# Moving the interpolation weights of 20 sampling units among four engines in a fused attention and expert kernel

### Which function is being tuned?

```python
# B=64, Q=256 queries, S2=120 context rows, D=256, H=16 heads, NK=5 points, HD=16
q    = layernorm(x);  K, V = ctx @ Wk.T + bk, ctx @ Wv.T + bv;  Qp = q @ Wq.T + bq
off  = Qp @ Woff.T + boff                          # one offset per query, head and point
loc  = mod(ref_point + off + query_index, S2 - 1)
ix   = loc / (S2 - 1) * S2 - 0.5                   # fractional row
x0   = floor(ix); dx = ix - x0
sk   = 0.5 * ((1 - dx) * K[x0] + dx * K[x0 + 1])   # rows outside the context count as 0
sv   = 0.5 * ((1 - dx) * V[x0] + dx * V[x0 + 1])
attn = softmax(sum(Qp * sk) / sqrt(HD))            # over the 5 points
x    = x + concat_heads(sum(attn * sv)) @ Wo.T + bo
h    = layernorm(x);  r = softmax(h @ W_router.T + b_router)
x    = x + sum over the two largest r_e of r_e * (h @ W_e.T + b_e)
```

### What does the change do?

The 20 units are divided three ways. Five (points of one head group) are still spread by TensorE and clipped by VectorE, where it was 8. Five are fetched by DMA and clipped by GpSimd in one `tensor_scalar` with a maximum and a minimum, both per partition. Ten are fetched and clipped by ScalarE in two instructions, where it was 12. So 15 units per batch element are fetched instead of 12. The positions are shifted by half the context (`MIDDLE`), and one more row of differences supplies a constant that the new clip needs. The new clip's four buffers take the place of memory that the setup uses, so the first fetches into them wait for the setup's steps. Four pairs instead of 7 leave PSUM through VectorE, multiplied; six instead of 3 are copied by ScalarE and multiplied by GpSimd. The order tables are replaced whole (of `DIFFER`, the exceptions for single batch elements, nothing is shown), and three waits are added on VectorE.

```diff
@@ -46,20 +48,23 @@
 HALF = H // 2
 POS = H * NK
 ROWS = HALF * NK
-DIRECT = (1, 3, 7, 9, 11, 15, 17, 19)
-RAMPED = tuple(u for u in range(UNITS) if u not in DIRECT)
-ND, NR = len(DIRECT), len(RAMPED)
+DIRECT = (3, 7, 11, 15, 19)
+CLAMPED = (1, 5, 9, 13, 17)
+RAMPED = tuple(u for u in range(UNITS) if u not in DIRECT and u not in CLAMPED)
+FETCHED = tuple(u for u in range(UNITS) if u not in DIRECT)
+ND, NC, NR, NX = len(DIRECT), len(CLAMPED), len(RAMPED), len(FETCHED)
 DROWS = GH * ND
-RUNS = ((3, 0, 1, 5), (1, 0, 2, 3), (1, 1, 2, 2), (0, 0, 1, 5), (2, 0, 1, 5))
+RUNS = tuple((g, 0, 1, NK) for g in (3, 1, 0, 2))
 ROW_UNITS = [HG * (k + step * n) + g for g, k, step, count in RUNS for n in range(count)]
 SPREAD = GH * ND
 ONE = 3 * SPREAD
 REP = P // H
 QR = Q // REP
 CD = 2
-CR = 6
+CR = 7
+CC = 4
 VB = 4
-FUSED = (0, 1, 3, 4, 6, 7, 9)
+FUSED = (1, 3, 6, 8)
 PLAIN = tuple(m for m in range(PAIRS) if m not in FUSED)
 NF, NP = len(FUSED), len(PLAIN)
 XB = 3
...
-    s = c[:, C_ROW:C_ROW + 9]
+    s = c[:, C_ROW:C_ROW + 11]
     s[:, R_SCALE] = np.float32(S2 / (S2 - 1))
-    s[:, R_SHIFT] = -0.5
+    s[:, R_SHIFT] = -0.5 - MIDDLE
     s[:, R_ONE] = row == ONE
     s[:, R_LESS] = -1
     s[:, R_POW] = -0.5
     s[:, R_EPS] = EPS
-    s[:, R_RAMP] = row
+    s[:, R_RAMP] = np.where(row == S2 + 1, OUTSIDE, row - MIDDLE)
+    s[:, R_LOW] = np.where(row == S2 + 1, 1, row - 1 - MIDDLE)
+    s[:, R_HIGH] = np.where(row == S2 + 1, 1, row - MIDDLE)
     s[:, R_KEYS] = row % 32 < HD
     s[:, R_VALUES] = row % 32 >= HD
...
-        spread[ONE, s, :S2 + 1] = 1 - np.arange(S2 + 1)
+        spread[ONE, s, :S2 + 1] = MIDDLE + 1 - np.arange(S2 + 1)
...
@@ -144,218 +151,214 @@
 PLAN = {
...
-    "spread": (1.75, 3, 5.75, 7.5, 11, 13.5, 14, 19.5), "bound": (0, 0.5, 5.5, 8.5, 9.5, 11.75, 19, 19.5),
-    "fetch": (1.75, 2.5, 3.5, 5.5, 7, 8.25, 10.25, 11.75, 11.75, 12.5, 13.5, 21.75),
-    "relu": (1, 1.75, 3.5, 5.25, 5.25, 8, 9.5, 11.25, 12.75, 15.5, 17.25, 18),
-    "cap": (2, 4.75, 4.75, 7.25, 8, 9.25, 10.75, 12, 16.75, 17.75, 19.25, 19.5),
-    "gather": (3.25, 7, 9, 10.75, 11.25, 14.25, 14.5, 17.25, 19.75, 21.5), "gather_out": (8.25, 17.5, 20.25),
...
+    "gather": (2.25, 5.25, 6.5, 8, 12.75, 16.25, 17.75, 18.5, 20, 21.25),
+    "gather_out": (6.75, 11, 16.75, 17.25, 20.75, 24.5), "times_q": (6.25, 18.5, 19.25, 23.5, 24.25, 25.25),
...
+    "key_out": (5.25, 10.5, 18, 21), "spread": (3.25, 5, 7.75, 12.75, 16.25), "bound": (0.25, 3.25, 12.5, 14.5, 18.25),
+    "fetch": (-8, -6.25, -5.25, -2.5, -1.75, -1.75, -1.75, -1.25, 2.25, 5.25, 6.75, 7.25, 10.75, 12, 13.25),
+    "relu": (-3.25, -0.5, 7.25, 8.75, 9.75, 10.25, 10.75, 16, 16, 18),
+    "cap": (-1.25, 7, 7.25, 9.5, 10.75, 13, 17, 18.25, 18.25, 19.75), "clamp": (2.5, 3.75, 10.75, 14, 18),
...
         first_use = sb("first_use", [P, 1])
 
 
-        room = sb("room", [P, 3 * DC * D + 2 * DC * POS + 2 * D + S_ALL])
+        room = sb("room", [P, CC * GH * Q])
+        clip_c = room[:, 0:CC * GH * Q].rearrange("p (c n) -> p c n", c=CC)
...
@@ -583,19 +588,29 @@
         router_loads = [(flat(wr_sb[:, :, :]), wr), (flat(br_sb[:, :, :]), br)]
         nS, nV = len(S_JOBS), len(V_JOBS)
 
+        def kind_of(u):
+
+            return (DIRECT, clip_d, CD) if u in DIRECT else (CLAMPED, clip_c, CC) if u in CLAMPED else (RAMPED, clip_r, CR)
+
         def place(b, u):
 
-            return ND * b.n + DIRECT.index(u) if u in DIRECT else NR * b.n + RAMPED.index(u)
+            kind = kind_of(u)[0]
+            return len(kind) * b.n + kind.index(u)
 
         def clip_of(b, u):
 
-            return clip_d[:, place(b, u) % CD, :] if u in DIRECT else clip_r[:, place(b, u) % CR, :]
+            _, buffers, count = kind_of(u)
+            return buffers[:, place(b, u) % count, :]
+
+        def landing(b, u):
+
+            return fetched_c[place(b, u) % CC] if u in CLAMPED else fetched_r[place(b, u) % CR]
 
         def clip_free(eng, b, u):
 
-            kind, buffers = (DIRECT, CD) if u in DIRECT else (RAMPED, CR)
-            if place(b, u) >= buffers:
-                before, which = divmod(place(b, u) - buffers, len(kind))
+            kind, _, count = kind_of(u)
+            if place(b, u) >= count:
+                before, which = divmod(place(b, u) - count, len(kind))
                 eng.wait_ge(gather_full, UNITS * before + kind[which] + 1)
 
...
             def fetch(b, u):
 
-                if u == RAMPED[0]:
+                if b.n == 0 and u in CLAMPED[:CC]:
+                    sp.wait_ge(setup_mm, 3)
+                    sp.wait_ge(wq_split, 2)
+                    sp.wait_ge(setup_v, 7)
+                    sp.wait_ge(pos_begun, 2)
+                if u == FETCHED[0]:
                     sp.wait_ge(ix_stored[b.par], 16 * (b.pair + 1))
                 clip_free(sp, b, u)
-                sp.dma_start(clip_of(b, u), bass.AP(units_ix.tensor, (b.par * NR + (ROW_UNITS.index(u) - ND)) * GH * Q, [[0, P], [1, GH * Q]])
-                             ).then_inc(fetched[place(b, u) % CR], 16)
+                sp.dma_start(clip_of(b, u), bass.AP(units_ix.tensor, (b.par * NX + (ROW_UNITS.index(u) - ND)) * GH * Q, [[0, P], [1, GH * Q]])
+                             ).then_inc(landing(b, u), 16)
 
             def head_weights(b):
 
@@ -736,7 +756,7 @@
                 for b, _ in due("store_ix", s):
                     store_ix(b)
                 for b, n in due("fetch", s):
-                    fetch(b, RAMPED[n])
+                    fetch(b, FETCHED[n])
                 for b, _ in due("positions", s):
                     positions(b)
...
@@ -798,6 +818,12 @@
                 nc.gpsimd.tensor_tensor(flat(mx_lo[:, :, :]), flat(mx_t[:, :, :]), flat(upper[:, :, :]), ALU.subtract
                                         ).then_inc(mx_lo_done, 1)
 
+            def clamp(b, u):
+
+                pool.wait_ge(landing(b, u), 16 * (place(b, u) // CC + 1))
+                nc.gpsimd.tensor_scalar(clip_of(b, u), clip_of(b, u), rowc(R_LOW), rowc(R_HIGH), ALU.max, ALU.min
+                                        ).then_inc(clamp_done, 1)
+
             def times_q(b, n):
 
                 m = PLAIN[n]
@@ -846,6 +872,8 @@
                     setup_experts(n)
                 for b, _ in due("norm", s):
                     norm(b)
+                for b, n in due("clamp", s):
+                    clamp(b, CLAMPED[n])
                 for b, n in due("times_q", s):
                     times_q(b, n)
...
             def relu(b, u):
 
-                act.wait_ge(fetched[place(b, u) % CR], 16 * (place(b, u) // CR + 1))
+                act.wait_ge(landing(b, u), 16 * (place(b, u) // CR + 1))
                 nc.scalar.activation(clip_of(b, u), clip_of(b, u), ACT.Relu, bias=rowc(R_RAMP), scale=-1.0
                                      ).then_inc(relu_done, 1)
...
@@ -1074,11 +1102,13 @@
                 dve.wait_ge(stats_done, QT * (b.n + 1))
                 if b.has(1):
                     dve.wait_ge(rstd_done, b.n)
+                    dve.wait_ge(xn_done, b.n)
                 nc.vector.tensor_copy(seen[:, :], stats[:, 0, 0:1])
                 for t in range(QT):
                     nc.vector.bn_aggr(moments[:, t, :], stats[:, t, :]).then_inc(moments_done, 1)
 
             def norm_apply(b):
+                dve.wait_ge(moments_done, QT * (b.n + 1))
                 dve.wait_ge(rstd_done, b.n + 1)
                 if b.has(1):
                     dve.wait_ge(xn_t_full, b.n)
...
             def moe_apply(b):
+                dve.wait_ge(m_moments_done, QT * (b.n + 1))
                 dve.wait_ge(m_rstd_done, b.n + 1)
...
                 if u in DIRECT:
                     pe.wait_ge(bound_done, place(b, u) + 1)
                 else:
-                    pe.wait_ge(cap_done, place(b, u) + 1)
+                    pe.wait_ge(clamp_done if u in CLAMPED else cap_done, place(b, u) + 1)
```

More of the change, by code:

```diff
@@ L39 @@
 UPPER = 0xFFFFF000
+MIDDLE = S2 // 2
+OUTSIDE = 1000
 LEFT = -NK // 2
@@ L91, in constants @@
             c[r - 1, C_DIFF + r] = -0.5
+    c[:S2, C_DIFF + S2 + 1] = 0.5
     row = np.arange(P)
@@ L158 @@
[L158 to L167, removed]
@@ L179 @@
[L179 to L189, removed]
@@ L190 @@
[L190 to L195, removed]
@@ new lines @@
+    2: {
+        "norm_stats": -41.5, "norm": -56.75, "norm_apply": -32.75, "xn_t_out": -23.5, "xn_split": -13.5,
+        "xn_lower": -22, "offsets": -12, "position_start": -13.25, "position_turns": -13.25, "position_modulo": -12.25,
+        "position_below": -10, "position_wrap": -10, "position": -12, "position_hi": -11.75, "position_rest": -6.5,
+        "position_mid": -10.25, "position_low": -5.25, "context": -52.25, "context_out": -21,
+        "keys_values": (-10.75, -9.75), "differences": -6.75, "queries": (-5.5, -4), "queries_out": (-3.75, -2.5),
+        "gather": (0.75, 1.75, 3.5, 6.5, 9.5, 13.75, 14, 18.5, 20.5, 21.5),
+        "gather_out": (4.75, 7.25, 10.25, 14.75, 17.5, 22), "times_q": (4.25, 18.5, 20, 21.5, 23.75, 25.5),
```

(93 more changed lines are left out.)

266 lines of the change are left out of this document (98 added, 168 removed).

### What does the profiler show before the change?

One profiled execution on the slowest core, in us unless ns is written; L12 is line 12 of the kernel. 1 busy time (PEld: TensorE's weight loads), 2 busy tenths in 40 slices (PEclk: granted clock), 3 DMA queues, 4 the chain that ended last, 5 costly groups with the idle time before them and its releaser, 6 DMA issues.

```text
span 424.9 us, 10239 instructions; the slowest of 8 cores (414.2 to 424.9 us)
## 1 busy us (share of the span) xinstructions
PE 351.9 (83%) x3056; PEld 221.8 (52%) x3056; DVE 326.7 (77%) x717; ACT 276.2 (65%) x384; POOL 202.5 (48%) x189
## 2 busy tenths in 40 slices
PE   2234776986878799999999899999999898888795
PEld 2122342542435456565657576665666565666563
DVE  2185485586889689999998898889888888988553
ACT  0124999899998667959968769878789562211110
POOL 2033412402773177549443683595338546656413
PEclk9978797998999799999999999999999999998979
DMA  6947587676783935664465644680756400101000
GB/s 177 287 174 221 163 267 212 191 251 200 194 248 87 301 101 179 176 225 140 136 187 178 198 148 112 231 278 19 205 164 249 145 19 2 37 2 49 3 25 25
DMA packets 29247, 65.93 MB, mean 155 GB/s; under 512 B 6802, under 2 KB 15794, under 8 KB 28938
## 3 DMA queue, kind: packets, MB, share of 16 engines
q1 hardware_dynamic: 28383, 65.26, 49.9%
q10 hardware_dynamic: 811, 0.02, 0.1%
HBM read 61.41 MB, written 2.49 MB: 150 GB/s over the span
## 4 chain that ended last, share of the span: by engine, by line
PE 56%; DVE 15%; issue 12%; ACT 7%; DMA 5%; SPq 1%; ACTq 1%; POOL 1%; DVEq 1%; POOLq 0%
PE expert_ps L1698 15%; PE gather_ps L1536 12%; PE spread_ps L1517 5%; PE misc L1558 3%; PE misc L1591 3%; DMA boff_sb<-in_boff_col 3%; DVE clip_d L1068 3%; PE misc L1634 3%; PE expert_ps L1693 3%; PE spread_ps L1698 3%; ACT clip_r L890 2%; PE misc L1577 2%; ACT clip_r L896 2%; PE misc L1650 2%; DVE prod_v L1216 2%
## 5 line engine op out<-in xcount | busy, mean ns | idle before, releaser
L890 ACT ACTIVATE clip_r<-clip_r,cons 128x1024 f32<-128x1024 f32 x96 | 108.5, 1144 | 5.5 <-DMA clip_r<-units_ix 5.5
L896 ACT ACTIVATE clip_r<-clip_r 128x1024 f32<-128x1024 f32 x96 | 98.5, 1051 | 1.4
L816 POOL TENSOR_TENSOR sum_v<-sum_v,prod_v 128x512 f32<-128x512 f32 x56 | 72.9, 1310 | 42.0 <-DVE prod_v L1216 41.6
L1068 DVE TENSOR_SCALAR clip_d<-spread_ps 128x1024 f32<-128x1024 f32 x64 | 77.8, 1215 | 18.7 <-PE spread_ps L1517 18.7
L1536 PE MATMUL gather_ps<-clip_r,dkv 128*32 128x256 f32 x768 | 60.4, 399 | 10.4 <-ACT clip_r L896 7.5
L808 POOL TENSOR_TENSOR gathered<-gathered,q_x 128x512 f32<-128x512 f32 x24 | 31.4, 1308 | 55.4 <-ACT gathered L907 55.4
L1698 PE MATMUL expert_ps<-we_hi,mx_lo 128*128 128x512 f32 x104 | 52.6, 506 | 0.0
L1517 PE MATMUL spread_ps<-pos,spread 128*128 128x256 bf16 x256 | 40.9, 285 | 7.6 <-DVE clip_d L1068 5.8
L1536 PE MATMUL gather_ps<-clip_d,dkv 128*32 128x256 f32 x512 | 41.5, 395 | 3.5 <-DVE clip_d L1068 3.4
L1216 DVE TENSOR_TENSOR prod_v<-misc,gathered 128x512 f32<-128x512 f32 x56 | 38.3, 684 | 7.7 <-PE misc L1558 6.8
L1698 PE MATMUL expert_ps<-we_lo,mx_hi 128*128 128x512 f32 x104 | 42.4, 408 | 0.0
(11 more groups left out here) (148 smaller groups left out, 641.7 us busy)
## 6 DMA issues: line engine op xcount, KB each, us to landing
clip_r<-units_ix SPq DMA_DIRECT2D x96, 512.0 KB, 5.1
x_sb<-in_x SPq DMA_DIRECT2D x8, 256.0 KB, 6.2
gathered<-in_we SPq DMA_DIRECT2D x1, 2048.0 KB, 17.1
stream<-in_x SPq DMA_DIRECT2D x8, 256.0 KB, 5.5
out<-stream SPq DMA_DIRECT2D x8, 256.0 KB, 2.3
spread<-in_spread SPq DMA_DIRECT2D x1, 1024.0 KB, 14.7
ctx_sb<-in_ctx SPq DMA_DIRECT2D x8, 120.0 KB, 6.1
pr_part<-pr_parts SPq DMA_DIRECT2D x24, 40.0 KB, 2.5
```

The lines of the kernel that those rows point to most:

```text
L816: nc.gpsimd.tensor_tensor(s, s, prod_v[:, (m - HP) % VB, :], ALU.add).then_inc(sum_v_done[m % HP], 1)
L890: nc.scalar.activation(clip_of(b, u), clip_of(b, u), ACT.Relu, bias=rowc(R_RAMP), scale=-1.0).then_inc(relu_done, 1)
L896: nc.scalar.activation(clip_of(b, u), clip_of(b, u), ACT.Relu, bias=1.0, scale=-1.0).then_inc(cap_done, 1)
L1068: nc.vector.tensor_scalar(clip_of(b, u), spread_ps[:, :], 0.0, 1.0, ALU.max, ALU.min).then_inc(bound_done, 1)
```

### How fast was the old version?

| | |
|---|---|
| median of 3 runs | 430.29 us (430.06 to 439.44) |
| profiled execution | 426.5 us, its slowest core spans 424.9 us; the cores span 414.2 to 424.9 us |
| busy: TensorE, VectorE, ScalarE, GpSimd | 351.9 (83%), 326.7 (77%), 276.2 (65%), 202.5 us (48%) |
| ScalarE's second clip instruction | 96 of 1051 ns, 98.5 us |
| ScalarE's copies of gathered pairs | 24 of 576 ns, 13.8 us |
| GpSimd's multiplications with the queries | 24 of 1308 ns, 31.4 us |
| fetches of positions | 96 of 512 KB, median 5.1 us to landing |
| DMA traffic | 65.93 MB, 155 GB/s mean; share of the 16 engines 49.9% on the main queue |

### What happened to the run time?

Run time went up by 15.6%.

| | before | after |
|---|---|---|
| median time | 430.62 us | 497.08 us |
| ratio, 95% interval | | 1.156 (1.150 to 1.162): slower |
| span of the profiled core | 424.9 us | 494.9 us |
| busy: TensorE, VectorE, ScalarE, GpSimd | 351.9, 326.7, 276.2, 202.5 us | 369.8, 308.7, 258.3, 383.4 us |

The page of the kernel after, first the busy times, then its groups of instructions (line, engine, operation, output and inputs, count, then busy time and mean, then the idle time ahead and what ended it). They answer to the earlier trace rows.

A forecast was written before the change was run, and what follows sets the result against it. TensorE was taken to bound the steady stage; 15 us of spread work, some waits and perhaps 3 us of ramp-up made 18 to 21 us, less some 4 for late arrivals: 430.3 - 15 = 415 us, 80% between 404 and 427.

The forecast's parts named there:

- What the change takes off the other engines: Removed work: TensorE 15 us and about 3 us of waiting, VectorE 45 us, ScalarE 35 us less 14 us of added copies.
- The price of the clip: GpSimd's 40 added clips of 128x1024: estimated at 1.2 to 2.4 us each, 48 to 97 us in all.
- The comparison of whole-span sums: Whole run: GpSimd's busy time goes from 202 us to between 280 and 330, still below TensorE's remaining 337.
- The strongest way to the other side: Clip takes 2.4 us or more, GpSimd paces the gathers, fetches come later in the ramp-up: 437 us; slower by over 2%: 0.08.
- The late fetches: Fetches rise from 96 to 120; some 4 us taken off the gain for fetches and clips that arrive late.
- The ramp-up: First 100 us, where ScalarE is busy for 64: perhaps 3 us gained by ScalarE's relief.
- The relief of TensorE: TensorE-bound steady stage: 15 us of spread work and some of its waits, about 3 us in all, come off the path.

### Why was the prediction wrong?

The kernel was forecast 3.6% faster (415 us) and became 15.6% slower (497 us). The main cause: GpSimd's clip takes 3.82 us, 153 us in all, and with the multiplications that also moved there GpSimd became the engine that sets the pace. With the clips cut to 32 of 1024 columns and all else as changed, the ratio to the kernel before was 1.037 (441.9 us) in place of 1.156, so their length makes about 51 of the 66 us lost. With eight short clips that keep GpSimd busy for as long (378 us against 383), the ratio was 1.186.

- **What the change takes off the other engines** was read rightly for each instruction, but not in sum. VectorE's evictions (1215 ns) and fused multiplications (680 ns), ScalarE's clips (1146 ns) and copies (581 ns) kept their durations, and TensorE's spread fell from 40.9 to 28.2 us of busy time, 13 us where 15 were forecast. But VectorE's busy time fell by 18 us (326.7 to 308.7), not by the 45 of the work removed: instructions that stayed were stretched, the normalisations alone from 11.7 to 21.3 us. And TensorE, forecast at 337 us, rose from 351.9 to 369.8: the matmuls of its gathers took 410 to 434 ns where they had taken 395 to 399, at a mean granted clock of 0.908 where it was 0.950.
- **The price of the clip is the term that failed.** It was estimated at 1.2 to 2.4 us, on the argument that GpSimd's subtraction of the same size takes 2432 ns with two operands and the clip reads only one. A run with four forms of the instruction gave 2.79 us for one operation with a constant, 2.87 with the bound from a column, 3.67 with two operations and constants, and 3.87 for the form used. A single operand doesn't make the scalar form cheaper than the subtraction, and the second operation adds 0.9 to 1.0 us. The Trainium skill, page GPSIMD Engine Reference, section 3.1, puts the two-input addition at about 2.6 cycles per element, as the floor of reading two inputs, and the best loop at 1.8. By these figures, at the 1.2 GHz that the page gives, 1024 elements would take an estimated 2.2 us with two inputs and 1.5 us in the best loop, plus the start. The two-operand rows agree roughly (2432 ns); the one-operand rows (2793 ns and more) do not, and they decide.
- **The comparison of whole-span sums hid how little room there was.** The prediction set GpSimd's sum for the whole run (280 to 330 us) against TensorE's (337). In the middle stage, per batch element, TensorE had 39.5 us of work (197.4 us for five) and GpSimd 23.7 (118.4 for five). Three more multiplications and five clips make 23.7 + 3.9 + 5 x 3.82 = 46.7 us; the trace after shows 45.6 (228.1 for five). With the upper estimate of 2.4 us the same sum gives 39.6, no less than TensorE's, which was to fall by 1.9 of spread work. So the forecast's own range already reached the point where GpSimd takes over.
- **The strongest way to the other side was named** (a clip of 2.4 us or more, GpSimd sets the pace), with a chance of 8% and a time of 437 us. The mechanism was right; chance and size were too small, as the clip was 1.4 us dearer than its threshold.
- **The late fetches** that the prediction charged with a few us were not the loss. They did land later (median 8.4 to 8.7 us in place of 5.1). But with the clips cut, cutting 36 of the 120 fetches to a sixteenth as well left the ratio at 1.038 after 1.037.
- **The ramp-up failed in its sign.** Some 3 us were to be gained there by ScalarE's relief; the first batch element's attention ended 35 us later, at 165.8 in place of 130.4 us. With the clips cut it still ended 21 us late, at 151.3. That remainder is about the whole 3.7% that the clips do not explain. The extra fetches do not account for it, nor, as far as a run tells, do the moved multiplications: with the clips cut and three pairs on VectorE again, the ratio was 1.079 and the first attention ended at 154.8 us. In the first 130 us of the run with the clips cut, VectorE waited 20.1 us ahead of its fused multiplications for gathers, where it had waited 4.4, and the input rows kept it waiting 11.3 us, where it was 3.4. The queue that issues fetches and stores one after the other stood 53.2 us in the first 160 us at the stores of the positions, where it had stood 14.7; no wait is listed at the setup's steps, on which the first fetches into the new buffers also wait. This fits the replaced order of the steps, but no run had the old order with the new division, so it stays open.
- **The relief of TensorE exists, but is small.** With the clips cut, the five middle elements took 205.7 us where they had taken 209.9: 4 us gained, where the 15 to 18 us that the prediction put on this stage over eight elements would make 9 to 11.

A rival was that the clips slow VectorE down, and that this costs the time, not GpSimd's queue. VectorE is held up: its normalisations rose from 403 to 699 ns. The Trainium skill, page SBUF — State Buffer, section "SBUF: two separate sides", says that the two engines share a pair of ports, which one instruction holds to its end while the other waits. The trace agrees in that single normalisations took up to 1365 ns where the longest was 413. It does not agree for the clips themselves: two normalisations passed inside one clip of 3.78 us in 0.72 us together, and the measurement decides. On all eight cores the normalisations and bitwise operations averaged 0.54 us beside a clip alone, 0.41 with GpSimd idle, and 0.96 beside its two-operand work. VectorE's busy time was 302.5 us with the clips cut and 308.7 with whole ones, so the clips' own hold is a smaller part; what delays of that size pass on to other engines was not separated.

### What carries over to other kernels?

Before work is moved to an engine that has no row of that instruction, price it by a run or take a range that reaches well above the nearest row, and do the sum per step of the pipeline: the receiving engine's work per batch element against that of the engine that sets the pace. Half an engine's span idle is not half an engine free: 23.7 us of work in a 42 us step left room for four such clips under TensorE's 39.5, not five with three multiplications on top. And a price depends on how full the engine is: the same clips cost 12 points with 31 us more work beside them and 7 without, as far as two kernels with different placements of that work can be compared.

### What was unexpected of the hardware?

GpSimd's two-operand subtraction of 128x1024 takes 2432 ns, and the scalar operation that reads one operand takes 2793 ns with one bound and 3665 with two. A short one has a high floor: a clip of 32 columns had a mean of 488 to 511 ns.

A VectorE instruction can be held up through several GpSimd instructions that follow each other without a gap. A bitwise operation of VectorE on 128x512, in the run with eight clips of 32 columns (lines by source: shortest, median, longest duration):

```profile
L1297 DVE TENSOR_SCALAR upper<-mx_t x8: 427/483/6155, 184.5 to 477.9; 128x512 uint32<-128x512 uint32 x8
```

The one of 6155 ns did not stand beside clips. A series of clips had just ended, and five multiplications and additions of GpSimd ran through it; it ended 0.3 us after the last of them (timeline of VectorE, then of GpSimd: start, duration):

```profile
336.77 6.16 DVE L1297 TENSOR_SCALAR upper<-mx_t 128x512 uint32<-128x512 uint32 x1
332.96 3.56 POOL L826 TENSOR_SCALAR room<-room,cons 128x32 f32<-128x32 f32 x8 [1.55 <-DMA room<-units_ix]
336.47 1.28 POOL L836 TENSOR_TENSOR gathered<-gathered,q_x 128x512 f32<-128x512 f32 x1
337.71 1.27 POOL L844 TENSOR_TENSOR sum_v<-sum_v,prod_v 128x512 f32<-128x512 f32 x1
338.94 1.26 POOL L836 TENSOR_TENSOR gathered<-gathered,q_x 128x512 f32<-128x512 f32 x1
340.16 1.26 POOL L864 TENSOR_TENSOR stream<-stream,acc 128x512 f32<-128x512 f32 x1
341.38 1.26 POOL L844 TENSOR_TENSOR sum_v<-sum_v,prod_v 128x512 f32<-128x512 f32 x1
```

With whole clips the longest was 1042 ns, and before the change 641; why it became so much longer in this run was not examined. Clips alone hold such operations and the normalisations up little: on all cores these averaged 0.54 us beside a whole clip, 0.42 beside short ones, and 0.40 to 0.41 with GpSimd idle. Fills, which read nothing, do hold them up: in the run with two fills in place of each clip the normalisations took 922 and 1335 ns on average, where they took 699 and 716 with the clips and 403 and 408 before.
